# Four layers in one program region, with the fourth layer begun from SBUF inside the third

**Profile.** One profiled execution on the slowest core, in us unless ns is written; L12 is line 12 of the kernel. 1 busy time (PEld: TensorE's weight loads), 2 busy tenths in 40 slices (PEclk: granted clock), 3 DMA queues, 4 the chain that ended last, 5 costly groups with the idle time before them and its releaser, 6 DMA issues. The chain is left out here.

```text
span 3739.4 us, 40628 instructions
## 1 busy us (share of the span) xinstructions
PE 3314.9 (89%) x13808; PEld 1992.9 (53%) x13808; DVE 2402.2 (64%) x2086; ACT 1403.4 (38%) x1487; POOL 1526.8 (41%) x798
## 2 busy tenths in 40 slices
PE   4999999999999999999999999999998795677776
PEld 2444444454454454454454457777776684455554
DVE  2766666667666666666666747777776515367666
ACT  1452552542542633633634532222222222244343
POOL 1563463462562652643643643333333002133435
PEclk7999999999999999999999999999999897798988
DMA  3433423423413514604505500000000202000000
GB/s 95 110 98 84 112 78 102 96 72 102 117 51 102 136 33 113 147 10 125 141 20 132 130 12 30 27 32 24 22 22 12 105 1 118 12 23 34 34 22 34
DMA packets 70373, 259.02 MB, mean 69 GB/s; under 512 B 12336, under 2 KB 16048, under 8 KB 62768
## 3 DMA queue, kind: packets, MB, share of 16 engines
q1 hardware_dynamic: 54192, 172.84, 14.5%
q0 software_dynamic: 16000, 83.89, 10.6%
HBM read 47.76 MB, written 33.55 MB: 22 GB/s over the span
## 5 line engine op out<-in xcount | busy, mean ns | idle before, releaser
L1234 DVE TENSOR_REDUCE l_mcol<-psum 128x1 f32<-128x1024 f32 x640 | 769.8, 1222 | 398.2 <-PE psum L889 395.2
L739 ACT ACTIVATE l_probs<-psum 128x1024 f32<-128x1024 f32 x640 | 631.2, 1024 | 554.0 <-PE psum L889 317.0
L889 PE MATMUL psum<-l_stack 96*128 96x512 f32 (+2 forms) x2304 | 744.1, 445 | 75.8 <-ACT l_probs L739 33.2
L625 POOL TENSOR_TENSOR l_sums<-l_sums,l_probs 128x1024 f32<-128x1024 f32 x256 | 655.8, 2562 | 116.3 <-ACT l_probs L739 104.8
L889 PEld LDWEIGHTS psum<-l_stack 96*128 96x128 f32 (+2 forms) x2304 | 400.2, 192 | 490.6 <-ACT l_probs L739 181.3
L1001 PE MATMUL psum<-l_probs,l_v 128*32 128x512 f32 x2048 | 270.9, 604 | 0.0
L1035 PE MATMUL psum<-l_stack 128*128 128x512 f32 x768 | 252.9, 437 | 0.0
L1044 PE MATMUL psum<-l_probs,l_v 128*128 128x512 f32 x512 | 241.9, 595 | 1.4 <-ACT l_probs L739 1.4
L2343 POOL TENSOR_TENSOR l_sum<-l_sum,l_probs 128x1024 f32<-128x1024 f32 x48 | 120.1, 2502 | 214.1 <-ACT l_probs_hi L2401 214.1
L625 POOL TENSOR_TENSOR l_sums<-l_probs 128x1024 f32<-128x1024 f32 x48 | 114.5, 2386 | 224.7 <-ACT l_probs L739 195.7
L1476 POOL TENSOR_TENSOR l_acc<-l_acc,l_probs 128x1024 f32<-128x1024 f32 x48 | 134.7, 2807 | 146.0 <-ACT l_probs L1537 146.0
(11 more groups left out here) (276 smaller groups left out, 6061.0 us busy)
## 6 DMA issues: line engine op xcount, KB each, us to landing
l_stack<-l_probs SPq DMA_DIRECT2D x384, 128.0 KB, 2.9
l_sums<-l_probs POOLq DMA_DIRECT2D x48, 1024.0 KB, 7.0
l_x<-x SPq DMA_DIRECT2D x32, 1024.0 KB, 4.9
l_sums<-l_probs POOLq DMA_DIRECT2D x48, 512.0 KB, 4.9
l_stack<-l_combined SPq DMA_DIRECT2D x16, 1024.0 KB, 6.6
l_stack<-l_qm_km SPq DMA_DIRECT2D x16, 1024.0 KB, 4.6
l_sums<-l_probs SPq DMA_DIRECT2D x8, 1024.0 KB, 4.5
l_combined<-x SPq DMA_DIRECT2D x8, 1024.0 KB, 6.0
```

Of the source, the lines that this page charges most:

```text
L625: pool.tensor_tensor(dst, dst if t > 1 else pr[:, tile_at[hd, 0] % RING], pr[:, tile_at[hd, t] % RING], ALU.add)\
L739: act.activation(pr[:, e % RING], slots.tile(f"s_{hd}_{t}")[:], ACT.Exp, scale=scale).then_inc(exped.sem, 1)
L889: mm = pe.matmul(out, l, r[:, h * HALF:(h + 1) * HALF], start=i == 0, stop=i == len(left) - 1)
L1234: dve.tensor_reduce(mcol[:, i, t:t + 1], slots.tile(job)[:], AX.X, ALU.max).then_inc(slots.free_sem(job), 1)
```

**Timings so far.**

| | before |
|---|---|
| time, median of 3 runs | 3734.07 us (3731.18 to 3737.57) |
| profiled execution: time, span | 3741.09 us, 3739.4 us |
| granted TensorE clock, mean | 0.955 |
| busy in the span: PE, DVE, ACT, POOL | 3314.9, 2402.2, 1403.4, 1526.8 us |
| last layer: first sample's low part begun, span's end | 3176.93, 3739.4 us |
| stretch 3357 to 3421 us (about one entry of layer 3): PE, DVE, ACT, POOL busy | 51.13, 44.90, 26.67, 24.56 us, granted clock 0.89 |
| its first 16 us: PE busy | 4.98 + 3.66 us, clock 0.63 and 0.71 |

**Task.**

```python
# layer 0: group norm, a small convolutional gate, 8 heads of attention of 32 channels and 2 of 128,
#          a feed-forward part, group norm, plus the residual
# layer 1, each sample: h = group_norm(x); q, k, v = wq h, wk h, wv h
#          x + wp (v softmax(q^T k / sqrt(C))^T)
# layer 2, each sample (256 x 1024):
xbar = xf - mean(xf); A = xbar @ xbar.T / M
An = A / trace(A);  Y, Z = Newton-Schulz steps with An         # 256 x 256 matrices
root = YZY * sqrt(trace(A))
gate = sigmoid(MLP(column means of root)) and sigmoid(MLP(channel means of x))
out  = relu(batch_norm(x * gates)) + x
# layer 3, each sample: q, k of 32 channels, v of 256, with biases
energy = q^T k; attn = softmax(energy, -1)
out = gamma * (v @ attn^T) + x
```

**Modification.** All four layers share one block, and the waits for all stores at the end of layers 1 and 2 are gone. Layer 2's weights and first seven samples are loaded while layer 1 works on its last sample; its statistics, batch-norm constants and first two centred samples are computed between parts of that sample. TensorE waits only for the accumulators of layer 1 to be read out. Layer 3's weights are loaded and split during layer 2's chains; its first sample is split from layer 2's result in SBUF, after the first half's gates were applied, and its q is taken out between the relus of the second half. The first sample's projections and maxima take turns in two PSUM tiles instead of one. Within the entries of layer 3 the front begins two to three quarters earlier, the row of maxima is made at quarter 28, and a sample's split is made two entries ahead, at quarters 27 and 29 of the entry before the one that projects it. In layer 0 the second key product of layer 1's start moves ahead of the last group norm.

```diff
+                begin(act, "k1")
             act.wait_ge(gn[2][1].sem, gn[2][1].at(n, 4))
             for c in range(CK):
                 affine(2, n, fin, fin, c, acts)
-            if not follows:
-                begin(act, "k1")
...
+    begin_after = {1: "stats0", 3: "stats1", 5: "batch_norm", 7: "centre"}
...
+                sp.wait_ge(v_full.sem, v_full.at(n, VPARTS))
+                sp.wait_ge(q_lo.sem, q_lo.at(n, CK))
+                sp.wait_ge(xb_ready.sem, xb_ready.at(n, CK))
+                begin(sp)
...
-        sp.wait_ge(stored.sem, 16 * (B + 1))
...
+                if not follows and t == STAT_AFTER - 1:
+                    begin(pool)
...
+                if not follows and t in begin_after:
+                    begin(dve, begin_after[t])
...
+    begin_scalar_after = {(0, HALF_B - 1): "x_hi", (1, 1): "q"}
+    begin_vector_after = {(0, HALF_B - 1): "x_lo", (1, 1): "q"}
...
+    def begin_sync(sp):
+        sp.wait_ge(before.sem, before.at(B - 2, 16))
+        load(sp, 0)
         sp.dma_start(wt[:], w2).then_inc(w_in.sem, 16)
         sp.dma_start(vec[:], v2).then_inc(w_in.sem, 16)
-        for u in range(1, B):
-            load(u)
+        for u in range(1, B - 1):
+            load(sp, u)
+    def sync(sp, begin):
+        sp.wait_ge(before.sem, before.at(B - 1, 16))
+        load(sp, B - 1)
+        begin(sp)
         for u in range(B):
             sp.wait_ge(outs[u].sem, outs[u].per)
             if by_pool(u, 1):
                 sp.wait_ge(pools.sem, pools.done(0, f"out{u}"))
             sp.dma_start(x_out[u].rearrange("(c p) n -> p c n", p=P), x[:, u]).then_inc(stored.sem, 16)
-        sp.wait_ge(stored.sem, 16 * B)
...
+            if i == 0:
+                begin(act, "w_hi")
...
+                if (h, i) in begin_scalar_after:
+                    if (h, i) == min(begin_scalar_after):
+                        act.wait_ge(outs[0].sem, outs[0].per)
+                        act.wait_ge(pools.sem, pools.done(0, "out0"))
+                    begin(act, begin_scalar_after[h, i])
...
+        before_den(pe)
...
+            if u + 2 == HALF_B:
+                before_out(pe)
...
+    def begin_vector(dve, part):
+        if part == "batch_norm":
+            batch_norm(dve)
+        elif part == "centre":
+            for u in range(2):
+                centre(dve, u)
+        else:
+            sample_stats(dve, int(part[-1]))
...
+                if (h, u % HALF_B) in begin_vector_after:
+                    begin(dve, begin_vector_after[h, u % HALF_B])
...
-    front = {3: "q", 6: "k", 9: "v0", 12: "v1"}
-    front |= {15 + 2 * t: f"max{t}" for t in range(NT)}
+    front = {1: "q", 4: "k", 7: "v0", 10: "v1"}
+    front |= {12 + 2 * t: f"max{t}" for t in range(NT)}
+    ROW_AT = 28
+    LEADING_AT = 27
...
+    first_jobs = [front[i] for i in sorted(front)]
+    first_tile = {job: common.psum[2 + i % 2] for i, job in enumerate(first_jobs)}
...
-            if followed:
-                leading(n + 1, 1 - u, turn + u)
             for i in range(NT * QUARTERS):
                 t, quarter = i // QUARTERS, i % QUARTERS
                 if followed and i in front and front[i][0] in "qkv":
-                    evacuate(n + 1, 1 - u, front[i])
+                    evacuate(act, n + 1, 1 - u, front[i], slots.tile(front[i]))
                 if quarter == SCORES_AT and t + 2 < NT:
                     exp(n, t + 2)
                     if t == 0:
-                        kept(n, u)
+                        if not preceded:
+                            act.wait_ge(before.stored.sem, 16 * B)
+                        kept(n, u, x[:, u] if preceded else first_x)
+                if followed == 2 and i == LEADING_AT:
+                    leading(n + 2, u, turn + 1)
...
+            if followed:
+                maxima_row(n + 1, 1 - u)
             slots.wait_full(act, n, "den")
             if preceded:
                 act.wait_ge(divided.sem, divided.at(n - 1, CK))
             act.activation(inv[:], slots.tile("den")[:], ACT.Copy).then_inc(slots.free_sem("den"), 1)
-            if followed:
-                maxima_row(n + 1, 1 - u)
-        act.wait_ge(w_in.sem, 32)
-        act.wait_ge(gb_ready.sem, 2)
-        act.activation(whi[:], wraw[:], ACT.Copy).then_inc(w_hi_set.sem, 1)
-        leading(0, 0, 0)
-        for job in ("q", "k", "v0", "v1"):
-            evacuate(0, 0, job)
+        for job in ("k", "v0", "v1"):
+            evacuate(act, 0, 0, job, first_tile[job])
+        leading(1, 1, 0)
         maxima_row(0, 0)
+        relu_taken(act)
         entries(act, entry)
         take_out(B - 1, (B - 1) % UNROLL)
...
-        def front_job(n, u, job):
-            slots.wait_free(pe, n, job)
+        def front_job(n, u, job, tile=None):
+            if tile is None:
+                slots.wait_free(pe, n, job)
+                tile = slots.tile(job)
             if job == "q":
...
-            if followed:
-                maxima_row(n + 1)
+                if followed and i == ROW_AT:
+                    maxima_row(n + 1)
         pe.wait_ge(w_in.sem, 32)
         pe.wait_ge(set_up.sem, UNROLL)
         slots.open(pe)
         pe.sem_inc(exped.sem, NT)
         pe.sem_inc(pv_done.sem, SPLITS)
-        for i in sorted(front):
-            front_job(0, 0, front[i])
+        chains_drained(pe, range(B // 2))
+        for i, job in enumerate(first_jobs):
+            if i >= 2:
+                slots.wait_drained(pe, 0, first_jobs[i - 2])
+            front_job(0, 0, job, first_tile[job])
+        slots.wait_drained(pe, 0, first_jobs[-1])
         maxima_row(0)
+        chains_drained(pe, range(B // 2, B))
         entries(pe, entry)
...
+    def begin_scalar(act, part):
+        if part == "w_hi":
+            act.wait_ge(w_in.sem, 32)
+            act.wait_ge(gb_ready.sem, 2)
+            act.activation(whi[:], wraw[:], ACT.Copy).then_inc(w_hi_set.sem, 1)
+        elif part == "x_hi":
+            for c in range(CK):
+                act.activation(xhi[:, c], first_x[:, c], ACT.Copy).then_inc(x_hi.sem, 1)
+        else:
+            evacuate(act, 0, 0, part, first_tile[part])
...
+                if followed == 2 and i in (LEADING_AT, LEADING_AT + 2):
+                    x_rest(dve, n + 2, x[:, u], (i - LEADING_AT) // 2)
+        for job in first_jobs[1:]:
+            front_part(dve, 0, 0, job, first_tile[job])
+            if job == "v1":
+                for c in range(CK):
+                    x_rest(dve, 1, x[:, 1], c)
         entries(dve, entry)
...
         def _(pe):
             first.tensor(pe, second.begin_tensor)
             second.tensor(pe)
+            third.tensor(pe, *second.drained)
+            fourth.tensor(pe)
         @block.vector
         def _(dve):
             first.vector(dve, second.begin_vector)
-            second.vector(dve)
-    for layer in (third, fourth):
-        with nc.Block() as block:
-            block.sync(layer.sync)
-            block.gpsimd(layer.gpsimd)
-            block.scalar(layer.scalar)
-            block.tensor(layer.tensor)
-            block.vector(layer.vector)
+            second.vector(dve, third.begin_vector)
+            third.vector(dve, fourth.begin_vector)
+            fourth.vector(dve)
```

More of the change, by code:

```diff
@@ L160 @@
     begin_vector: object = None
+    drained: tuple = ()
+    x: object = None
 class Memory:
@@ L1145, in entry @@
                 front_job(n + 1, "v0")
+            else:
+                begin(pe, "k1")
             stat(n, 2, "stat_post")
@@ L1149, in entry @@
             else:
-                begin(pe, "k1")
                 for job in ("o0", "o1", "stat_post"):
@@ L1464, in begin_gpsimd, with gpsimd @@
             query_rests(pool, 0)
-    def gpsimd(pool):
+    def gpsimd(pool, begin):
         def entry(n, follows):
@@ L1721, in begin_vector, with vector @@
             key_rest(dve, 0, int(part[1]))
-    def vector(dve):
+    def vector(dve, begin):
         def value_rest(n, j):
@@ L1776, in vector, with den_drained, out_drained, layer2 @@
         entry(B - 1, False)
-    return Layer(sync, gpsimd, scalar, tensor, vector, stored, begin_sync, begin_gpsimd, begin_scalar, begin_tensor, begin_vector)
-def layer2(nc, sems, common, x_in, x_out, w2, v2):
+    def den_drained(eng):
+        slots.wait_drained(eng, B - 1, "den")
+    def out_drained(eng):
+        eng.wait_ge(po_read.sem, po_read.at(B - 1, CK))
+    return Layer(sync, gpsimd, scalar, tensor, vector, stored, begin_sync, begin_gpsimd, begin_scalar, begin_tensor, begin_vector, (den_drained, out_drained))
+def layer2(nc, sems, common, before, x_in, x_out, w2, v2):
     R = C // 8
@@ L1892, in gpsimd @@
             pool.tensor_tensor(sm[:, u, ROOT:ROOT + 1], sm[:, u, TRACE:TRACE + 1], power[:, 1, 0:1], ALU.pow).then_inc(pools.sem, 1)
+        slots[B - 1].wait_full(pool, "cov")
+        pool.wait_ge(pools.sem, pools.done(0, f"root{B - 1}"))
+        begin(pool)
         for u in range(B):
@@ L1897, in gpsimd, with scalar @@
```

(173 more changed lines are left out.)

56 lines of the change are left out of this document (16 added, 40 removed).

**Predicted.** Both layer borders were taken as uncovered serial stretches, with TensorE waiting at each layer 3 entry's start and binding layer 2's middle. The sum was 3734 - 25 - 38 - 40 = 3631 us, range 3602 to 3662.

**After the run.** Change in run time: -2.5%.

The changed kernel takes 3638.41 us, median of 4 runs (3633.87 to 3645.64), against 3734.12 us of the kernel before, also of 4 runs: a ratio of 0.9745, 95% interval 0.9725 to 0.9765. The profiled executions differ by 99.2 us (spans of 3640.2 and 3739.4 us).

The account below looks back on a forecast made before the run.

Parts of the forecast that it names:

- Border of layers 1 and 2: Between layer 1's row sums and layer 2's first transposes: samples loaded, counted and centred ahead save 25 us.
- the transposes can follow at once: At the end of layer 1's row sums: layer 2's first transposes start without the gap, 27.4 us at most.
- Border of layers 2 and 3: Up to layer 3's first scores: split begun 28.4 us earlier, maxima in two tiles about 10 us less; 38 us taken.
- The few microseconds lost on the way: Before layer 3's first scores: sharing ScalarE and VectorE with relus, and the second sample's split, cost a few us.
- Entries of layer 3: Low part moved to the entry before, row of maxima off the end: 4 to 8 us per entry, 40 us together.
- its case for slower: Layer 3's split at quarters 27, 29 and q's evacuation stretch seven entries by 10 us each: 3741 us; slower, chance 0.02.
- VectorE's 44.90 us in an entry are not reduced: In layer 3's entries: VectorE's work stays 44.90 us, so part of the wait may only move.

**Why the prediction was right, and which of its terms were off.**

The forecast was 3631 us with a range of 3602 to 3662; 3638.41 us was measured. The sum had three terms, 25, 38 and 40 us; they came out as 16.5, 40.4 and 38.9 us.

**The main cause of the faster time** is two serial stretches shortened and one wait taken out of a loop. Between layer 2's additions of the first half and layer 3's first scores 93.0 us became 52.6 (-40.4), and with layers 2 and 3 apart again it was 92.6 us and the kernel 42.4 us slower. Within layer 3 the split of x into high and low part, moved from the start of the entry that projects it to the end of the entry before, is the whole gain: with it put back alone, the stretch from the first scores to the last row sums was 487.1 us against 485.9 before and 447.0 after, and the kernel took 3687.07 us. The border of layers 1 and 2 gives the rest, 16.5 us by the traces; with layers 1 and 2 apart again the kernel took 3660.84 us.

**Border of layers 1 and 2: the term was mis-sized, 25 us against 16.5.** The step that failed read "the transposes can follow at once", with only the third sample's centring held back by VectorE. But the first sample's accumulator is free for the transposes only when VectorE has read its trace, and in VectorE's order that stands behind layer 1's reciprocal (6.55 us) and two products (2.36 us). TensorE waited 10.04 us for it, its granted clock was 0.63 from 2889 to 2900 us, and the second sample's trace came later too. With the trace read ahead of the reciprocal, layer 2's first half reached its additions 215.3 us after the start of layer 1's last reciprocal instead of 227.0, at a granted clock of 1.00 at the border. Against the 243.5 us of before that is 28.2 us, so by the traces the 25 us were there to be had, and the order of one engine kept them back in part. The time of that whole kernel was 3635.78 us, only 2.6 us less, within the spread of the two kernels' executions.

**Border of layers 2 and 3: right.** The forecast was 38 us: the split begun 28.4 us earlier, and the maxima in two tiles. The split began right behind the first half's additions, and the eight maxima, in two tiles, take about 9.9 us (eight reductions of 1.24 us) where product and reduction took turns for 19 us. The few microseconds lost on the way are the second sample's: it is stored, loaded again (4.26 and 4.87 us) and split before the maxima. With the split not made there, this stretch was 48.7 us instead of 52.6.

**Entries of layer 3: the sum came out for partly wrong reasons.** The forecast put the low part's removal and the earlier row of maxima together at 40 us. The low part alone is worth 48.3 us (with the split moved and front and row at their old places, the entries took 437.6 us against 485.9, and the kernel 3632.30 us), and the earlier front with the row of maxima takes 9.4 us of that back. That 38.9 us came out so near to 40 is luck: the gain of the split was taken 8 us too small, and the earlier front and row, counted as a gain or as nothing, cost 9.4 us. The forecast knew that q's evacuation at quarter 1 keeps ScalarE from the third exponential, but only in its case for slower. That exponential does start 12.5 us after the entry's first scores instead of 8.6, and the row of maxima wins 2.2 us at the entry's end. Which of the shifts costs the 9.4 us is open, as front and row were not tried apart: TensorE shows no wait for the exponential, but in three entries it waits 15.6 us instead of 11.8 for the reductions of the maxima. In three entries, the moved split alone cut TensorE's idle time by 12.6 us (12.9 us had been its wait for the low part) and its busy time by 7.4 us, at a clock of 0.94 instead of 0.89: here an idle stretch was paid for a second time in the products that followed it.

**"VectorE's 44.90 us in an entry are not reduced" was wrong.** In three entries VectorE was busy 134.71 us before and 121.35 after, 40.5 us in one. The low part of a sample took 6.70 us at the entry's start and takes 3.66 us in most entries now. In the trace before, VectorE's low part runs beside GpSimd's sums:

```profile
3363.75 3.42 POOL L2343 TENSOR_TENSOR l_sum<-l_probs 128x1024 f32<-128x1024 f32 x1 [9.59 <-ACT l_probs_hi L2401]
3368.02 2.44 POOL L2343 TENSOR_TENSOR l_sum<-l_sum,l_probs 128x1024 f32<-128x1024 f32 x1 [0.85 <-ACT l_probs_hi L2401]
```

```profile
3364.84 6.70 DVE L2531 TENSOR_TENSOR l_x_lo<-l_x,l_x_hi 128x1024 fp32r<-128x1024 f32 x2
```

GpSimd's sums end at 3367.17 and 3370.46. The two low parts, 1.21 us each where nothing disturbs them, end at 3371.54, 1.1 us after the second sum. The Trainium skill, SBUF — State Buffer, section "SBUF: two separate sides", says that a VectorE instruction with two SBUF inputs and a GpSimd instruction that reads SBUF share a pair of ports by an exclusive lock, which the one that starts first holds for its whole instruction. The rows agree: the low part, with both inputs in SBUF, takes from 1.21 to 3.42 us. The reductions of the maxima, whose only input is in PSUM, do not lengthen beside GpSimd, as here in the changed kernel:

```profile
3340.41 1.22 DVE L2647 TENSOR_REDUCE l_mcol<-psum 128x1 f32<-128x1024 f32 x1 [0.82 <-PE psum L2559]
3340.62 2.37 POOL L2417 TENSOR_TENSOR l_res<-l_res,l_x_gamma_bv 128x1024 f32<-128x1024 f32 x1
```

**What to carry to other kernels.**

When work of the next layer is begun inside the last, follow each hand-over through every engine's own order: a 0.15 us read behind 9 us of older work held TensorE for 10 us. In a loop, look for the operand preparation that stands at the start of an entry and can be made an entry earlier; that was worth 48.3 us in the loop here, of which 3.9 us came back ahead of it, where the second sample is now split. Test such a move apart from the schedule changes made with it, as one of them may be eating part of its gain.

**What the runs showed of the hardware that was not expected.**

- A VectorE subtraction of 128x1024 with both inputs in SBUF took 1.21 us alone and up to 3.42 us when GpSimd's sums ran beside it; a VectorE reduction of 128x1024 from PSUM took 1.21 to 1.23 us in all 64 cases of the trace before, in 44 of which a GpSimd addition ran beside it.
- In an 11 us stretch with 10.04 us of TensorE idle the mean granted clock was 0.63; with the gap closed it was 1.00, and four transposes took 0.66 us instead of 1.12.
- The start of layer 1's last reciprocal, after some 2890 us of unchanged work, differs by 11 us between eight executions (2883.9 to 2894.9 us), while the stretches behind it repeat within 1.1 us where the code is the same, apart from the fourth layer's entries (445.9 to 450.9 us).
